# Issuing the first loads from ScalarE, and adding the convolution's bias with one bf16 matmul per pair

### What is the reference?

```python
xp = x.reshape(B, T // 2, 2, C)                        # T // 2 = 125, C = 256
fused = einsum('btkc,ock->bto', xp, conv_w) + conv_b   # the convolution and its bias
fused = layernorm(fused, ln1_g, ln1_b)
h = layernorm(gelu(fused + mean(xp, axis=2)), ln2_g, ln2_b)
a = layernorm(h)
h = h + softmax(causal(a @ qk @ a.T / 16)) @ a @ ov
n = layernorm(h)                                       # then a feed-forward of width 1024, ternary weights
h = h + bitlinear(silu(bitlinear(n, w_gate)) * bitlinear(n, w_up), w_down)
```

### Which lines change?

ScalarE issues the loads of the first sequence, of the bias and of the first LayerNorm's gain, ahead of its first step. SyncE issues the others, in the order of the new LOADS. The bias stands as three bf16 parts (rounded, the rest rounded, the rest of that) on 32 partitions each, twice side by side, so that one bf16 matmul of 512 columns adds it to both sequences of a pair. In the first pair it comes after the convolution's matmuls, in the others before them. There are 9 warm-up matmuls in place of 11. The lists of steps stay, but for the two new steps of the bias at VectorE's start.

```diff
-WARMUPS = 11
+WARMUPS = 9
 VECTOR_ORDER = """
-    bias_parts:0 bias_rest:0 double_ln1:0 sum_x:0 ...
+    bias_parts:0 bias_left:0 bias_middle:0 bias_rest:0
+    double_ln1:0 sum_x:0 ...
-LOADS = ("conv_w0", "bias", "first_xT0", "conv_w1", "b1", "first_xT1", "ln1", "xT1", "xT2", "ln2", "qk", "ov",
+LOADS = ("conv_w0", "conv_w1", "first_xT1", "b1", "xT1", "xT2", "ln2", "qk", "ov",
          "xT3", "xT4", "w_raw0", "w_raw1", "w_raw2", "xT5", "xT6", "xT7")
+SCALAR_LOADS = ("first_xT0", "bias", "ln1")
...
-        bias_ones = sb("bias_ones", [2 * BIAS_COPIES, T], F32R)
+        bias_ones = sb("bias_ones", [BIAS_PARTS * BIAS_COPIES, T], BF16)
-        bias_rows = sb("bias_rows", [2 * BIAS_COPIES, C], F32R)
+        bias_left = sb("bias_left", [BIAS_PARTS * BIAS_COPIES, C])
+        bias_mid = sb("bias_mid", [BIAS_PARTS * BIAS_COPIES, C], BF16)
+        bias_rows = sb("bias_rows", [BIAS_PARTS * BIAS_COPIES, PAIR, C], BF16)
...
+            act.dma_start(xT[:, 0, :, :].rearrange("p j t -> p (j t)"),
+                          x_turned[0, :, 0:KC * T]).then_inc(loaded["first_xT0"], 16)
+            act.dma_start(bias_c[:, :], bias).then_inc(loaded["bias"], 16)
+            act.dma_start(vec[:, 0, :], ln1).then_inc(loaded["ln1"], 16)
             for stage, n in ORDERS["scalar"]:
...
-                dve.tensor_copy(bias_hi[:, :], bias_c[:, :]).then_inc(signal("bias_parts", 0), 1)
+                dve.tensor_copy(bias_rows[:, :, :], bias_c[:, :].rearrange("p (n c) -> p n c", n=1).broadcast_to(
+                    [BIAS_PARTS * BIAS_COPIES, PAIR, C])).then_inc(signal("bias_parts", 0), 1)
+            def bias_left_of(_):
+                dve.tensor_tensor(bias_left[:, :], bias_c[:, :], bias_rows[:, 0, :], ALU.subtract)...
+            def bias_middle(_):
+                dve.tensor_copy(bias_mid[:, :], bias_left[:, :])...
+            def bias_rest(_):
+                for n in range(PAIR):
+                    dve.tensor_copy(bias_rows[middle, n, :], bias_mid[middle, :])
+                    last = dve.tensor_tensor(bias_rows[low, n, :], bias_left[low, :], bias_mid[low, :], ALU.subtract)
...
             def conv(p):
                 bank = take_bank("conv", p)
+                def add_bias(start):
+                    pe.wait_ge(*done("bias_rest", 0))
+                    pe.wait_ge(filled, 1)
+                    return pe.matmul(bank[0:T, :], bias_ones[:, :], bias_rows[:, :, :].rearrange("p n c -> p (n c)"),
+                                     start=start, stop=not start)
+                if p:
+                    add_bias(True)
                 for n in range(PAIR):
                     ...
-                        pe.matmul(dst, xT[:, PAIR * p + n, j, :], conv_sb[:, j, :], start=(j == 0), stop=False)
-                    pe.wait_ge(*done("bias_rest", 0))
-                    pe.wait_ge(filled, 1)
-                    last = pe.matmul(dst, bias_ones[:, :], bias_rows[:, :], start=False, stop=True)
+                        last = pe.matmul(dst, xT[:, PAIR * p + n, j, :], conv_sb[:, j, :],
+                                         start=(p == 0 and n == 0 and j == 0),
+                                         stop=(p > 0 and n == PAIR - 1 and j == KC - 1))
+                if not p:
+                    last = add_bias(False)
                 last.then_inc(signal("conv", p), 1)
```

More of the change, by code:

```diff
@@ L29 @@
 BIAS_COPIES = 32
+BIAS_PARTS = 3
 HN_BUFS = 2
@@ L62 @@
 VECTOR_ORDER = """
-    bias_parts:0 bias_rest:0 double_ln1:0 sum_x:0 stats_1:0 stats_1:1 moments_1:0 scale_1:1 scale_1:0 add_skip:0
+    bias_parts:0 bias_left:0 bias_middle:0 bias_rest:0
+    double_ln1:0 sum_x:0 stats_1:0 stats_1:1 moments_1:0 scale_1:1 scale_1:0 add_skip:0
     add_skip:1 stats_1:3 stats_1:2 stats_2:0 moments_1:1 stats_2:1 moments_2:0 scale_1:2 scale_2:1 scale_2:0
@@ L189, in build_audio_tower @@
         conv_sb = sb("conv_sb", [P, KC, C])
-        bias_c = sb("bias_c", [2 * BIAS_COPIES, C])
-        bias_hi = sb("bias_hi", [2 * BIAS_COPIES, C], F32R)
-        bias_rows = sb("bias_rows", [2 * BIAS_COPIES, C], F32R)
+        bias_c = sb("bias_c", [BIAS_PARTS * BIAS_COPIES, C])
+        bias_left = sb("bias_left", [BIAS_PARTS * BIAS_COPIES, C])
+        bias_mid = sb("bias_mid", [BIAS_PARTS * BIAS_COPIES, C], BF16)
+        bias_rows = sb("bias_rows", [BIAS_PARTS * BIAS_COPIES, PAIR, C], BF16)
         b1_cols = sb("b1_cols", [P, CC])
@@ L240, in build_audio_tower @@
              "step_quant", "u_max", "u_top", "u_inv", "u_scale", "step_down"))
-        loaded = {name: sem(f"loaded_{name}") for name in LOADS}
+        loaded = {name: sem(f"loaded_{name}") for name in LOADS + SCALAR_LOADS}
         ones_filled = sem("ones_filled")
@@ L360, in load @@
                     sp.dma_start(conv_sb[:, js, :], conv_w[:, js, :]).then_inc(loaded[name], 16)
-                elif name == "bias":
-                    sp.dma_start(bias_c[:, :], bias).then_inc(loaded[name], 16)
                 elif name == "b1":
                     sp.dma_start(b1_cols[:, :], b1).then_inc(loaded[name], 16)
-                elif name == "ln1":
-                    sp.dma_start(vec[:, 0, :], ln1).then_inc(loaded[name], 16)
                 elif name == "ln2":
@@ L381, in load @@
                 else:
-                    n = int(name[len("first_xT"):])
-                    sp.dma_start(xT[:, n, :, :].rearrange("p j t -> p (j t)"),
-                                 x_turned[0, :, n * KC * T:(n + 1) * KC * T]).then_inc(loaded[name], 16)
+                    sp.dma_start(xT[:, 1, :, :].rearrange("p j t -> p (j t)"),
+                                 x_turned[0, :, KC * T:2 * KC * T]).then_inc(loaded[name], 16)
             def turn_q(p):
@@ L426, in _ @@
             pool.memset(minus_share[:, :], -1.0 / C)
-            pool.memset(bias_ones[:, :].bitcast(F32), 1.0 / BIAS_COPIES).then_inc(filled, 1)
+            pool.memset(bias_ones[:, :], 1.0 / BIAS_COPIES).then_inc(filled, 1)
             pool.wait_ge(filled, 1)
@@ L761, in bias_parts @@
                 dve.wait_ge(loaded["bias"], 16)
-                dve.tensor_copy(bias_hi[:, :], bias_c[:, :]).then_inc(signal("bias_parts", 0), 1)
-            def bias_rest(_):
[L765 to L769, removed]
+                dve.tensor_copy(bias_rows[:, :, :], bias_c[:, :].rearrange("p (n c) -> p n c", n=1).broadcast_to(
+                    [BIAS_PARTS * BIAS_COPIES, PAIR, C])).then_inc(signal("bias_parts", 0), 1)
+            def bias_left_of(_):
+                dve.wait_ge(*done("bias_parts", 0))
+                dve.tensor_tensor(bias_left[:, :], bias_c[:, :], bias_rows[:, 0, :],
+                                  ALU.subtract).then_inc(signal("bias_left", 0), 1)
+            def bias_middle(_):
+                dve.wait_ge(*done("bias_left", 0))
+                dve.tensor_copy(bias_mid[:, :], bias_left[:, :]).then_inc(signal("bias_middle", 0), 1)
+            def bias_rest(_):
+                dve.wait_ge(*done("bias_middle", 0))
+                middle = slice(BIAS_COPIES, 2 * BIAS_COPIES)
+                low = slice(2 * BIAS_COPIES, 3 * BIAS_COPIES)
+                for n in range(PAIR):
+                    dve.tensor_copy(bias_rows[middle, n, :], bias_mid[middle, :])
+                    last = dve.tensor_tensor(bias_rows[low, n, :], bias_left[low, :], bias_mid[low, :], ALU.subtract)
+                last.then_inc(signal("bias_rest", 0), 1)
             def double_ln1(_):
@@ L1104, in add_ffn @@
                                          op1=ALU.add).then_inc(signal("add_ffn", i), 1)
-            steps = {"bias_parts": bias_parts, "bias_rest": bias_rest, "double_ln1": double_ln1,
+            steps = {"bias_parts": bias_parts, "bias_left": bias_left_of,
+                     "bias_middle": bias_middle, "bias_rest": bias_rest, "double_ln1": double_ln1,
                      "attn_hi": attn_hi_of, "attn_lo": attn_lo_of, "weight_abs": weight_abs,
@@ L1334 @@
         "conv_w": conv_w.reshape(c, cc, P, 2).transpose(2, 3, 1, 0).reshape(P, 2 * cc, c),
-        "bias": np.tile(np.asarray(L0_tok_conv_b), (2 * BIAS_COPIES, 1)),
+        "bias": np.tile(np.asarray(L0_tok_conv_b), (BIAS_PARTS * BIAS_COPIES, 1)),
         "b1": b1.reshape(cc, P).transpose(1, 0),
```

### Where does the old version spend its time?

The page is one execution under the profiler, slowest core; times in us unless marked ns, Lnnn a source line. Parts: engine busy times, 40 slices in busy tenths (PEclk is TensorE's granted clock), DMA queues, the critical chain, the costliest instruction groups (busy, mean ns, idle before and its releaser), DMA issues.

```text
span 144.5 us, 3055 instructions; the slowest of 8 cores (143.5 to 144.5 us)
## 1 busy us (share of the span) xinstructions
PE 137.0 (95%) x872; PEld 112.2 (78%) x872; DVE 127.8 (88%) x345; ACT 107.5 (74%) x197; POOL 106.8 (74%) x197
## 2 busy tenths in 40 slices
PE   7599999799999999998999999999999999999991
PEld 7577767567689978997878787877977778778990
DVE  5235799999998996998999999999999999999981
ACT  3000815695857894699989999999999999998920
POOL 7008999354599917694865879958999999899560
PEclk9999999999999999999999999999999999999999
DMA  3899999960000000000000000123012304349345
GB/s 89 228 278 303 308 329 324 328 242 0 0 2 0 7 0 0 2 5 0 0 0 0 7 0 0 36 39 73 5 35 56 56 0 79 73 74 244 110 129 161
DMA packets 12729, 13.08 MB, mean 90 GB/s; under 512 B 9221, under 2 KB 9919, under 8 KB 12330
## 3 DMA queue, kind: packets, MB, share of 16 engines
q1 hardware_dynamic: 12662, 12.87, 31.5%
q10 hardware_dynamic: 52, 0.03, 0.1%
HBM read 8.75 MB, written 2.05 MB: 75 GB/s over the span
## 4 chain that ended last, share of the span: by engine, by line
PE 76%; DVE 12%; issue 4%; DMA 3%; ACT 2%; SPq 1%; DVEq 0%
PE ring L1153 18%; PE gate_ps L1285 10%; PE up_ps L1285 10%; PE ring L1306 10%; PE ring L1184 8%; DMA xT<-in_x_turned 3%; PE ring L1256 3%; PE ring L1276 3%; PE ring L1238 3%; PE ring L1156 3%; PE ring L1176 2%; DVE stats L837 2%; PE ring L1165 2%; PE ring L1248 1%; PE ring L1215 1%
## 5 line engine op out<-in xcount | busy, mean ns | idle before, releaser
L1153 PE MATMUL ring<-conv_sb,xT 128*125 128x256 f32 x128 | 31.4, 388 | 2.6 <-DMA xT<-in_x_turned 1.5
L1153 PEld LDWEIGHTS ring<-conv_sb,xT 128*125 128x125 f32 x128 | 22.7, 187 | 6.8 <-DMA xT<-in_x_turned 1.7
L1059 DVE TENSOR_TENSOR u<-u,up_ps 125x1024 f32<-125x1024 f32 x16 | 19.4, 1211 | 0.5 <-PE up_ps L1285 0.4
L1064 DVE TENSOR_REDUCE u_max<-u 125x1 f32<-125x1024 f32 x16 | 19.2, 1207 | 0.0
L479 POOL TENSOR_TENSOR rstd<-mv,neg_half 125x2 f32<-125x2 f32 x22 | 16.7, 763 | 2.5 <-DVE mv L844 2.4
L722 ACT ACTIVATE u<-gate_ps,step_gate 125x1024 f32<-125x1024 f32 x16 | 18.0, 1123 | 0.5 <-PE gate_ps L1285 0.3
L1285 PE MATMUL up_ps<-w_tern,qT 128*125 128x512 bf16 x64 | 16.5, 380 | 0.3 <-DVE qT L1046 0.3
L1285 PE MATMUL gate_ps<-w_tern,qT 128*125 128x512 bf16 x64 | 16.5, 380 | 0.0
L563 POOL TENSOR_SCALAR u<-u,u_scale 125x1024 f32<-125x1024 f32 x14 | 15.8, 1130 | 0.3 <-DVE u_scale L1079 0.3
L1306 PE MATMUL ring<-w_tern,uT 128*125 128x256 bf16 x128 | 16.0, 273 | 0.0
L1306 PEld LDWEIGHTS ring<-w_tern,uT 128*125 128x125 bf16 x128 | 14.2, 137 | 1.1
(11 more groups left out here) (150 smaller groups left out, 381.0 us busy)
## 6 DMA issues: line engine op xcount, KB each, us to landing
xT<-in_x_turned SPq DMA_DIRECT2D x7, 500.0 KB, 10.7
out_rows<-rows SPq DMA_DIRECT2D x7, 224.0 KB
w_raw<-in_w_gate SPq DMA_DIRECT2D x1, 1024.0 KB, 12.9
w_raw<-in_w_up SPq DMA_DIRECT2D x1, 1024.0 KB, 15.9
w_raw<-in_w_down SPq DMA_DIRECT2D x1, 1024.0 KB, 18.9
conv_sb<-in_conv_w SPq DMA_DIRECT2D x2, 256.0 KB, 4.2
xT<-in_x_turned SPq DMA_DIRECT2D x2, 250.0 KB, 5.0
vec<-in_ln SPq DMA_DIRECT2D x1, 256.0 KB, 8.2
```

Source lines behind the costliest of these rows:

```text
L1059: dve.tensor_tensor(u[0:T, i % U_BUFS, :], u[0:T, i % U_BUFS, :], up_ps[0:T, :], ALU.mult).then_inc(signal("times_up", i), 1)
L1064: dve.tensor_reduce(u_max[0:T, i:i + 1], u[0:T, i % U_BUFS, :], AX_X, ALU.max, apply_absolute_value=True).then_inc(signal("u_max", i), 1)
L1153: pe.matmul(dst, xT[:, PAIR * p + n, j, :], conv_sb[:, j, :], start=(j == 0), stop=False)
```

### How long did it take before?

| What | Value |
| --- | --- |
| Time, median of 3 runs (lowest to highest) | 147.17 us (146.65 to 147.35) |
| Time of the profiled execution | 146.94 us |
| Span of its slowest core; of the others | 144.5 us; 143.5 us and more |
| Busy: TensorE, VectorE, ScalarE, GpSimd | 95%, 88%, 74%, 74% of the span |
| Chain that ended last: TensorE, VectorE, DMA, ScalarE | 76%, 12%, 3%, 2% |
| Granted TensorE clock of the cores | 0.997 to 1.000 |

### What did the forecast say?

TensorE was taken to bound the kernel after its start, with VectorE close behind. Of 4.7 us open (start 1.5, bias matmuls 3.2), about 1 us each was to arrive: 147.17 - 2.1 = 145.1 us, range 143.6 to 146.4.

### What happened to the run time?

The kernel now needs 0.82% more time.

The changed kernel takes 148.39 us (median of 5 runs, 148.06 to 149.01) against 147.29 us (146.65 to 147.40) for the kernel before in the same series. The ratio is 1.0082, with a 95% interval of 1.0046 to 1.0117: it is slower by about 1.1 us, where 2.1 us less was predicted.

The account below looks back on a forecast made before the run.

Parts of the forecast that it names:

- the landing of the first sequence: At the start: the first sequence's load was to take the same 4.93 us from issue to landing as before.
- ScalarE issues the first sequence at about 0.7 us: At the start: issued at 0.7 instead of 1.80 us, the first sequence lands at 5.3 instead of 6.78 us, 1.5 us gained.
- The bias should land near 5 us: VectorE's start: bias lands near 5 us, takes some 2.5 us to prepare, ready before the first pair at about 9 us.
- One bf16 matmul for a pair saves 0.40 us: TensorE, each pair: one bias matmul of 0.22 us replaces two of 0.31 us, saving 0.40 a pair, 3.2 in all.
- TensorE's gain soon meets VectorE: Between 28 and 56 us: VectorE is busy 26.89 of 28.00 us, so its idle 1.1 us limits work taken from TensorE.
- About 1 us passes from the start: Up to the fifth convolution: qk lands only about 1 us sooner and VectorE is nearly full, so about 1 us passes.
- about 1 more from the bias: After the fifth convolution: the bias matmuls bring about 1 us, as much as VectorE's idle 1.1 us allows.
- The other way: Strongest opposite case: queues share one saturated supply, x of pair 1 and qk land later, 148.0 us; chance of slower 0.04.

### Why was the prediction wrong?

The main cause of the slowdown is lost TensorE clock in the first convolution. The change cut the warm-up matmuls from 11 to 9 while the first sequence landed later on half of the cores, and TensorE stood idle for as much as 3 us in between. On five cores the clock had not risen when the warm-ups ended, on two it had and fell again; on these seven a part of the convolution or all of it ran at half clock. On the slowest core its 16 matmul rows took 6.71 us, most of them 0.63 to 0.79 us; at full clock they take 3.62 (second pair). With 18 warm-ups in place of 9 and nothing else altered, no core had such a row and the kernel went from 0.8% slower than the kernel before (ratio 1.0082, 1.0046 to 1.0117) to 0.3% faster (0.9969, 0.9944 to 0.9994), which is 1.1% or 1.7 us.

So two steps of the prediction failed: the landing of the first sequence, taken to last as long as before, and the cut of the warm-ups, which got no term in the sum. The clock is about one half of the 3.2 us between forecast and result; the other half is the gain that did not come (0.3% with the clock held, where 1.4% was forecast).

The Trainium skill ("TensorE: Matmul & The Clock Gate", section "HAM oscillation — how this bites in real kernels") says that a wait for a DMA between stretches of matmuls can let the clock fall. Cores 0 and 2 of this trace agree: warm-up rows of 0.27 us, a wait of 3.0 and 3.1 us for the first sequence, then a granted clock of 0.50. The slowest core is another case, as none of its warm-up rows took less than 0.42 us.

- **ScalarE issues the first sequence at about 0.7 us, and it is there at 5.3 us, 1.5 us earlier than before.** The issue came at 0.73 us. The landing was a failed step: it was taken to last 4.93 us as before, and took 4.9 to 5.7 us on four cores and 6.8 to 7.1 us on the other four, so that the convolution began at 5.7 to 7.9 us, against 6.3 to 6.9 us before. From 3 to 6 us the DMA engines were busy at a share of 0.88 to 1.06, against 0.74 to 0.94 before, and the earlier issue from a second queue brought no earlier supply on the whole: the two halves of the convolution's weights went from a median of 3.9 to 4.5 us, by core, to 5.2 to 7.2 us. The Trainium skill ("DMA: Bandwidth & Descriptors", section "Issuing engines are not separate DMA queues") states that starting DMAs from several engines saves only the time to issue them. The trace agrees: the first sequence was issued 1.1 us earlier (0.73 against 1.80 us) and reached the slowest core 0.8 us later.
- **The bias should land near 5 us and be ready before the first pair needs it at about 9 us.** VectorE began it at 6.9 to 9.1 us. The 2.5 us of preparation was sized right (2.58 us), but it stands ahead of the LayerNorm gain and of zx in VectorE's order. With the clock held by 18 warm-ups, the four cores with a late bias ended at 143.3 to 144.1 us and the four others at 141.8 to 142.5 us.
- **One bf16 matmul for a pair saves 0.40 us.** Right in itself: 0.22 us in place of 0.62.
- **TensorE's gain soon meets VectorE.** Right, and worse than said. The wait for VectorE ahead of the fifth convolution grew from at most 1.2 us to between 1.3 and 2.6 us, and on core 3 of the changed kernel the clock fell there too (granted clock 0.54 from 27 to 30 us). With the new bias, the old loads and 18 warm-ups the clock fell to half after that wait on six of eight cores. With 10 filler matmuls in the wait it stayed full, and the ratio went from 0.9971 to 0.9946 (0.9919 to 0.9972), a difference that the intervals don't separate.
- **About 1 us passes from the start and about 1 more from the bias, 2.1 us in all.** Not reached even with the clock held: the new bias, the old loads, 18 warm-ups and fillers give 0.5%, 0.8 us. On core 7 it took, from the fifth convolution to the last matmuls, 110.97 us before and 110.34 us after, so the bias brings 0.6 us there, not 1. With 11 warm-ups and the old loads the new bias gave nothing (1.0003).
- **The other way, with a chance of 0.04 for slower: the queues share one supply, x of pair 1 and qk land later, the order of steps fits badly, 148.0 us.** It had nearly the right time and, in the shared supply, a part of the reason; that the time agrees is luck. What came late was the bias and the first sequence, and most of the cost was clock. qk was there at 13.7 to 16.1 us, against 14.3 to 15.6 us before, and on the slowest core 0.8 us sooner (14.78 against 15.60 us).

What stays open: two queues were 0.4% slower than one with 9 warm-ups, 0.2% with 11 and not at all with 18, where the one queue loses clock elsewhere. None of these is outside the intervals. No kernel here is the kernel before with 9 warm-ups; that nine are too few is seen with the new bias, on one queue and on two. Also open is the end after the last matmuls, 0.3 to 0.9 us longer in the profile of the changed kernel.

### What carries over to other kernels?

Warm-up matmuls should reach the landing of the first operand on the slowest core, not on the typical one; whoever moves the first loads should read on every core whether the warm-ups themselves became faster, the gap between the last of them and the first real matmul, and the durations of the matmuls behind it. Time taken off TensorE ahead of a wait becomes a longer wait, and a longer wait can cost the clock of what follows; cheap filler matmuls in an unused bank held it here. A second queue brought issues forward here, not bytes: check which small load that others wait for is now behind large ones.

### What did the runs show of the hardware?

Which core is late goes by pairs of neighbours (0 and 1, 2 and 3, ...). Busy time from 3 to 6 us of cores 2 and 3 of the changed kernel, then of the kernel before; the last number is GB/s:

```profile
3.00:6.00 3.00, 1.60 (x11) 1.41 (x9) 0.06 (x1) 0.43 (x1) 0.56 (x2) 1.00 0.88 158
...
3.00:6.00 3.00, 2.47 (x12) 2.17 (x11) 0.06 (x1) 0.42 (x1) 0.56 (x2) 1.00 1.06 321
```

```profile
3.00:6.00 3.00, 2.72 (x15) 2.53 (x13) 1.04 (x4) 0.00 (x0) 0.56 (x2) 1.00 0.92 224
...
3.00:6.00 3.00, 2.43 (x15) 2.24 (x13) 1.02 (x4) 0.00 (x0) 0.56 (x2) 1.00 0.94 210
```

In the three profiles with two queues, all 12 pairs have one core at 150 to 188 GB/s and one at 256 to 330 GB/s there, and which of the two it is changes. With all loads on SyncE, cores moved 169 to 224 GB/s in the kernel before and 164 to 250 GB/s over all six such profiles. The Trainium skill ("HBM Reference", section "Specifications (TRN2)") states that two neighbours share one HBM domain; that would fit, but no run here shows that the division is made there.

The granted clock in the profile's rows read 1.00 on core 7 from 6 to 14 us while the median row of its convolution took 0.63 us, and 1.00 during its warm-ups, of which no row took less than 0.42 us. On this core the slow stretch is seen in the durations alone; its mean granted clock over the whole profile is 1.000.
